# One graph, attention and feed-forward layer on one core: first products of the matrix engine, window counting and output stores rearranged

### What does this kernel compute?

```python
xn = layernorm(x)                                   # x: 1250 nodes x 512, f32; 20000 edges (src, dst), sorted by dst
# GNN: mean of the neighbours
msg   = segment_sum(xn[src], dst); deg = segment_sum(1, dst)
h     = xn @ W_self + (msg / max(deg, 1)) @ W_neigh + b
h     = where(h >= 0, h, 0.01 * h);  gnn = h / max(norm(h), 1e-12)
# linear attention, 8 heads of 64
q, k, v = split(xn @ w_qkv);  qf, kf = elu(q) + 1, elu(k) + 1
kv      = kf^T v;             z = qf . sum(kf)
mix     = (qf kv / (z + 1e-6)) @ w_proj + b_proj
x = x + gnn + mix
# FFN, weights rounded to {-1, 0, 1} x a scale for each group of 128
x = x + bitlinear(silu(bitlinear(xn2, w_gate)) * bitlinear(xn2, w_up), w_down)   # xn2 = layernorm(x)
```

### What does the change do?

Five edits. (1) TensorE multiplies a 128x128 identity by itself 48 times, into a bank not yet in use, as soon as the identity is there, ahead of the first transposes. (2) The K product of the first tile goes through all four chunks pass by pass (high x high, low rows x high weights, high rows x low weights), each pass waiting for its own operand. (3) VectorE reads a word of the windows where it is first used, in place of two words in each of ten steps of the Q and PROJ stages. (4) Window 0 has five rounds of its own in PROJ steps 3 to 7; its rest is in step 8, window 1 in step 9, window 2 and on in NEIGH steps 0 to 9. (5) The output leaves in twelve stores of one block each: ten from SyncE's queue, two (the second and fourth block of the last chunk) from ScalarE's.

```diff
--- before.py
+++ after.py
@@ -245,6 +245,7 @@
         T_BANK, K_BANK, V_BANK, ACC_BANK = 0, 2, 4, 6
         EDGE_BANK, RANGE_BANK = 0, 1
         ATT_BANK = 4
+        WARM = 48
         A_BANK, S_BANK = 6, 4
 
         def cols(i):
@@ -259,11 +260,11 @@
             n = w % WPT
             return cnt[q][w // WPT % CNT_PAIRS][:, :, n * WD:(n + 1) * WD]
 
-        SPLIT_FIRST, SPLIT_ROUNDS = 3, 4
-        MIX_WINDOWS = {SPLIT_FIRST + SPLIT_ROUNDS: 0, 8: 1, 9: 2}
+        SPLIT_FIRST, SPLIT_ROUNDS = 3, 5
+        MIX_WINDOWS = {SPLIT_FIRST + SPLIT_ROUNDS: 0, 9: 1}
         HEAD_LEAD = 2
-        P_WINDOWS = 3
-        LOOP_WINDOWS = P_WINDOWS + NT - 1
+        P_WINDOWS = 2
+        LOOP_WINDOWS = P_WINDOWS + NT
 
         def loop_windows(s):
 
@@ -494,11 +495,12 @@
             for j in range(2, FT):
                 load_t(j)
                 load_td(j)
-            for c in range(CH):
-                out_chunk(sp, c, 0, KC // 2)
-                if c < CH - 1:
-                    out_chunk(sp, c, KC // 2, KC)
-            sp.wait_ge(out_done, 16 * 2 * CH)
+            for c in range(CH - 1):
+                for n in range(KC):
+                    out_chunk(sp, c, n, n + 1)
+            for n in (0, 2):
+                out_chunk(sp, CH - 1, n, n + 1)
+            sp.wait_ge(out_done, 16 * KC * CH)
 
         @block.gpsimd
         def _(pool):
@@ -729,8 +731,7 @@
                     act.wait_ge(ones_set, 1)
                     act.activation(pn[0][:, :, 0:2], ones_f[:, :].unsqueeze(1).to_broadcast([P, NT, 2]), ACT.Copy
                                    ).then_inc(ones_set, 1)
-                if i < NT - 1:
-                    counts_out(P_WINDOWS + i)
+                counts_out(P_WINDOWS + i)
                 if i < P_UNITS:
                     weight_slot(MIX_UNITS + i)
 
@@ -875,7 +876,8 @@
                     down_scaled(t, "d2")
                 if t == 0:
                     std2(NT - 1)
-            out_chunk(act, CH - 1, KC // 2, KC)
+            for n in (1, 3):
+                out_chunk(act, CH - 1, n, n + 1)
 
         @block.vector
         def _(dve):
@@ -1077,8 +1079,13 @@
                 dve.tensor_tensor(pn[1][0:r, i, :], ps[0:r, V_BANK + i % 2, :], pn[0][0:r, i, 2:2 + D].bitcast(F32),
                                   ALU.subtract).then_inc(p_ready, 1)
 
-            words = []
+            words = {}
             turn = [0]
+
+            def load_words(n0, n1):
+                for n in range(n0, n1):
+                    if n not in words:
+                        words[n] = load_word(dve, n)
 
             def pair_rows(w, m, c):
                 dve.tensor_tensor(lo_hot[0:UK, m:m + PAIR, :],
@@ -1097,6 +1104,7 @@
             def head_rows_of(w):
                 if w >= NWIN:
                     return
+                load_words(w // 2, w // 2 + 1)
                 if w == 0:
                     dve.wait_ge(gnn_const, 2)
                 if w >= HEADS:
@@ -1117,6 +1125,7 @@
 
             def tail_rows_of(w):
                 t = w // WPT
+                load_words(2 * t, 2 * t + 2)
                 done = SPLIT_ROUNDS if w == 0 else 0
                 tails = split[0] if w == 0 else dve.snap(tail_rounds(words[w // 2], FIELD * (w % 2) + 8))
                 last = dve.snap(turn[0] + tails)
@@ -1144,8 +1153,8 @@
                         scales()
                 if s == WORDS_AT:
                     windows_out()
-                if WORDS_AT < s <= WORDS_AT + NT:
-                    words.extend(load_word(dve, n) for n in range(2 * (s - WORDS_AT - 1), 2 * (s - WORDS_AT)))
+                if s == WORDS_AT + 1:
+                    load_words(0, 2)
                 if ATT_LAG <= s < NT + ATT_LAG:
                     divide(s - ATT_LAG)
                 if YT_LAG <= s < NT + YT_LAG:
@@ -1169,6 +1178,8 @@
                 head_rows_of(P_WINDOWS + i + HEAD_LEAD)
                 if i >= 1:
                     neighbours_low(i - 1)
+            tail_rows_of(LOOP_WINDOWS)
+            head_rows_of(LOOP_WINDOWS + HEAD_LEAD)
             neighbours_low(NT - 1)
 
             def degree(d):
@@ -1339,6 +1350,15 @@
                                [(lambda q, k=k: left[q][:, k, cols(i)], lambda q, k=k: w_of(blk, q)[:, k, :])
                                 for k in range(KC)], parts, onto)
 
+            def first_rows():
+                for n, (ql, qr) in enumerate([(0, 0), (1, 0), (0, 1)]):
+                    pe.wait_ge(xnT_ready if ql else th_ready, 1)
+                    for k in range(KC):
+                        pe.wait_ge(k_low if qr else kv_high, k + 1)
+                        last = pe.matmul(ps[:, K_BANK, :], xnT[ql][:, k, cols(0)], w_of(K_, qr)[:, k, :],
+                                         start=(n == 0 and k == 0), stop=(n == 2 and k == KC - 1))
+                return last
+
             def kv_accumulate(i):
                 r = ROWS[i]
                 pe.wait_ge(kf_ready, i + 1)
@@ -1375,14 +1395,20 @@
                 pe.matmul(ps[0:1, EDGE_BANK, NWIN:2 * NWIN], wcol[:, 3:4], ident[0:NWIN, 0:NWIN], start=False, stop=True,
                           skip_group_check=True).then_inc(e_row, 1)
 
+            pe.wait_ge(ident_set, 1)
+            for _ in range(WARM):
+                pe.matmul(ps[:, K_BANK + 1, 0:P], ident16[:, :], ident16[:, :], start=True, stop=True, skip_group_check=True)
             pe.wait_ge(consts, 1)
             for s in range(NT + 3):
                 if 2 <= s < NT + 2:
                     i = s - 2
-                    pe.wait_ge(xnT_ready, i + 1)
                     if i >= 2:
                         pe.wait_ge(kf_ready, i - 1)
-                    node_rows(i, K_, K_BANK + i % 2, parts=k_low if i == 0 else None).then_inc(k_done, 1)
+                    if i == 0:
+                        first_rows().then_inc(k_done, 1)
+                    else:
+                        pe.wait_ge(xnT_ready, i + 1)
+                        node_rows(i, K_, K_BANK + i % 2).then_inc(k_done, 1)
                     if i >= 2:
                         pe.wait_ge(v_ready, i - 1)
                     last = node_rows(i, V_, V_BANK + i % 2, parts=v_low if i == 0 else None)
@@ -1532,8 +1558,7 @@
                 node_rows(i, NEIGH_, V_BANK + i % 2).then_inc(p_done, 1)
                 if i < P_UNITS:
                     weight_T(MIX_UNITS + i - 1)
-                if i < NT - 1:
-                    count_window(P_WINDOWS + i)
+                count_window(P_WINDOWS + i)
 
             def self_rows(d):
                 if d < 2:
```

### What does the profiler show before the change?

How to read it: one execution, slowest core, us unless ns; L and a number is a source line. 1 busy time by engine, 2 the same in 40 slices (tenths; PEclk the granted TensorE clock), 3 DMA queues, 4 the chain that set the end, 5 groups by cost and what they waited for, 6 DMA issues and landing times.

```text
span 486.4 us, 9576 instructions
## 1 busy us (share of the span) xinstructions
PE 458.8 (94%) x2748; PEld 389.7 (80%) x2748; DVE 398.0 (82%) x967; ACT 326.3 (67%) x783; POOL 179.1 (37%) x173
## 2 busy tenths in 40 slices
PE   3999999999899799999999999989999999999993
PEld 2788788789776477778887888878999999999983
DVE  5858645476888788896887888789999999999986
ACT  5286465613357868877888885368877887778761
POOL 3319300800400000000000000006899999999993
PEclk9999999999999999999999999999999999999997
DMA  8976332200023422332222211211011111100005
GB/s 309 355 252 216 94 104 64 86 1 2 7 89 100 132 58 79 96 98 67 67 67 73 89 51 34 77 34 55 2 32 34 32 34 33 34 11 3 0 10 203
DMA packets 34026, 38.75 MB, mean 80 GB/s; under 512 B 2350, under 2 KB 23246, under 8 KB 33968
## 3 DMA queue, kind: packets, MB, share of 16 engines
q1 hardware_dynamic: 33696, 37.69, 24.7%
q10 hardware_dynamic: 272, 0.36, 0.2%
HBM read 31.16 MB, written 6.89 MB: 78 GB/s over the span
## 4 chain that ended last, share of the span: by engine, by line
PE 70%; DVE 15%; issue 5%; ACT 5%; DVEq 2%; DMA 1%; SPq 1%
PE ps L1332 25%; PE ps L1624 20%; PE ps L1640 10%; PE ps L1428 5%; PE ps L1552 4%; DVE key_hot L1088 2%; DMA x_sb<-in_x 1%; PE ps L1348 1%; DVE lo_hot L1084 1%; PE ps L1322 1%; PE ps L1484 1%; DVE stats L899 1%; PE ps L1419 1%; DVE xn L912 1%; DVE x_sb L1216 1%
## 5 line engine op out<-in xcount | busy, mean ns | idle before, releaser
L568 POOL TENSOR_TENSOR up_s<-gate_s,up_s 128x512 f32<-128x512 f32 (+2 forms) x33 | 36.1, 1095 | 198.9 <-DVE up_s L1260 198.9
L1624 PE MATMUL ps<-xnT_h,t_w 128*128 128x384 f32 (+2 forms) x264 | 94.1, 357 | 1.2 <-DVE gate_s L1260 0.9
L1624 PE MATMUL ps<-xnT_l,t_w 128*128 128x384 f32 (+2 forms) x264 | 92.8, 352 | 0.0
L577 POOL TENSOR_TENSOR accT<-down_s,accT 128x512 f32<-128x512 f32 (+2 forms) x62 | 68.1, 1100 | 9.9 <-ACT down_s L819 8.8
L1084 DVE TENSOR_TENSOR lo_hot<-iota,edge 125x256 f16<-125x256 f16 x122 | 51.3, 421 | 22.8 <-PE ps L1428 14.0
L1332 PE MATMUL ps<-w_h,xnT_h 128*128 128x512 f32 (+1 forms) x160 | 66.3, 414 | 2.8 <-ACT ps L755 2.2
L1260 DVE SCALAR_TENSOR_TENSOR gate_s<-ps,sc,gate_s 128x512 f32<-128x512 f32 (+2 forms) x99 | 63.7, 644 | 1.1 <-ACT gate_s L819 0.5
L1332 PE MATMUL ps<-w_l,xnT_h 128*128 128x512 f32 (+1 forms) x160 | 63.7, 398 | 0.0
L1260 DVE SCALAR_TENSOR_TENSOR up_s<-ps,sc,up_s 128x512 f32<-128x512 f32 (+2 forms) x99 | 63.6, 642 | 0.0
L1332 PE MATMUL ps<-w_h,xnT_l 128*128 128x512 f32 (+1 forms) x160 | 63.3, 396 | 0.0
L1088 DVE TENSOR_SCALAR key_hot<-iota,edge 125x320 f16<-125x320 f16 x244 | 62.2, 297 | 0.1
(11 more groups left out here) (165 smaller groups left out, 1022.0 us busy)
## 6 DMA issues: line engine op xcount, KB each, us to landing
piece<-in_L_ffn_w_gate SPq DMA_DIRECT2D x11, 256.0 KB, 3.9
piece<-in_L_ffn_w_up SPq DMA_DIRECT2D x11, 256.0 KB, 3.7
piece<-in_L_ffn_w_down SPq DMA_DIRECT2D x11, 256.0 KB, 3.8
raw_f<-in_L_ffn_w_gate SPq DMA_DIRECT2D x11, 256.0 KB, 2.8
raw_f<-in_L_ffn_w_up SPq DMA_DIRECT2D x11, 256.0 KB, 2.9
ternary_gate_up<-t_out SPq DMA_DIRECT2D x22, 128.0 KB, 2.9
raw_f<-in_L_ffn_w_down SPq DMA_DIRECT2D x11, 256.0 KB, 3.1
tb_w<-ternary_gate_up SPq DMA_DIRECT2D x11, 256.0 KB, 2.8
```

The source lines that it names most:

```text
L568: pool.tensor_tensor(up_s[:, full_of(t) % 3, 0:w], gate_s[:, full_of(t) % 2, 0:w], up_s[:, full_of(t) % 3, 0:w], ALU.mult).then_inc(hid_re ...
L577: pool.tensor_tensor(acc_rows(t, slot), down_s[:, (add_turn(t, slot) - 1) % 3, 0:c1 - c0], acc_rows(t, slot), ALU.add).then_inc(added, 1)
L1624: last = pe.matmul(group_rows(t, slot), t_w[:, j % 3, part, n, :], xnT[q][:, n, c0:c1], start=(q == 0), stop=(q == 1))
```

### What were the times without the change?

| | before |
|---|---|
| median of 3 runs | 488.1 us |
| profiled execution: its time, its span | 488.25 us, 486.4 us |
| busy share: PE, DVE, ACT, POOL | 94%, 82%, 67%, 37% |
| chain that ended last: PE, DVE, issue, ACT, DMA | 70%, 15%, 5%, 5%, 1% |
| PE and DVE busy, 109 to 123 us (Q, attention) | 12.37 and 9.69 of 14 us |
| PE and DVE busy, 154 to 170 us (end of PROJ) | 12.25 and 12.85 of 16 us |
| PE and DVE busy, 170 to 212 us (NEIGH) | 41.97 and 36.62 of 42 us |
| PE and DVE busy, 228 to 290 us (loop) | 60.01 and 50.86 of 62 us |

### What happened to the run time?

The edit cost 1.0% of the run time.

The changed kernel takes 492.97 us (median of 6 runs, 492.38 to 493.75) against 487.94 us for the kernel before (median of 6): ratio 1.0101, 95% interval 1.0088 to 1.0114, so 5.0 us or 1.0% slower. Its profiled execution took 492.8 us, with a span of 490.9 us.

What follows compares the result with a forecast made beforehand. The prediction took TensorE as busy nearly throughout, with gains only where it waits. From 488.1 us it took 1.6, 1.2 and 0.9 and added 2.0 for reads in the loop: 486.4 us, range 484.4 to 488.7.

Steps and rivals of the forecast that it cites:

- Start: First K products: identity products bring full rate sooner, but the first accumulation still waits for VectorE's kf; gain 0.
- Attention: Q and attention stage: word reads leave VectorE's chain, so TensorE's 1.63 us wait behind them goes; gain 1.6 us.
- Fifth round of window 0: Window 0 in PROJ: last two rounds built a step apart, waits of 0.89 and 0.32 us go; gain 1.2 us.
- window 2 keeps its waits in its new place: Window 2, moved by the fifth round: its waits stay as they were, so the 1.2 us gain stands.
- Stores: End of kernel: last store has half its bytes, the other block already under way; estimated 0.9 us less.
- Reads in the loop: Loop over destinations: twelve reads, one in three ahead of a TensorE wait; eight of 0.37 us, 2.0 us counted.
- strongest way to the other side: Loop pays 0.45 us per read, 5.4 us, and attention's gain is lost: 491.4 us; slower by over 0.2% given 0.13.
- second condition: Attention stage, in the 491.4 us case: its gain is lost again at the projection's first wait.

### Why was the prediction wrong?

The main cause is the third edit. Of the words that describe the count windows, twelve of twenty are now read in the loop over destinations. Each read occupies VectorE's sequencer, and VectorE's next instruction comes later by it, on a path that TensorE waits for. With these twelve reads alone moved into the loop of the kernel before, it took 493.50 us against 487.92, and its loop 108.33 us against 103.00. With the reads alone put back ahead, the changed kernel fell from 492.97 to 489.33 us. The prediction, 486.4 us, had these reads at 2.0 us.

- **Start, counted as 0: right.** The identity products run from 2.12 to 7.30 us, and the first rows of K then start 0.24 to 0.26 us apart; before, with TensorE idle until 7.12 us, the second to the eighth took 0.43 us from start to start, against 0.23 later. (The Trainium skill, "TensorE: Matmul & The Clock Gate", Part 1, has an idle array at half rate and a busy one at full; the pace in these two traces agrees, while the granted clock on record reads 1.00 for both stretches.) But the chain of x's load, VectorE and ScalarE set the first accumulation of K and V: 24.85 us against 24.96.
- **Attention, counted as 1.6 us less: right, and 1.92.** The reads stood there on VectorE's path, and TensorE's wait of 1.63 us is gone.
- **Fifth round of window 0, counted as 1.2 us less: wrong.** Its two waits do go. But the step "window 2 keeps its waits in its new place" looked at the moved window alone, not at what the shift does to the rest: TensorE, now earlier, waits for a weight block, the neighbour product waits for VectorE, and window 12 comes straight behind window 11, while both need the one tail buffer. With the reads ahead, five rounds take 93.89 us in the projection (PROJ) and neighbour (NEIGH) stages and four take 92.23: a loss of 1.7 us where a gain of 1.2 was counted.
- **Stores, counted as 0.9 us less: not settled.** The tail behind the last output is shorter by some 0.7 us in the mean of the traces, within their scatter, and the stretch from the first FFN product to the end by 0.8; with the start and stores alone the kernel timed at 1.0012 of before (0.9994 to 1.0030).
- **Reads in the loop, counted as 2.0 us more: right in kind, wrong in size, and the step that turned the sign.** It took 0.37 us for a read, let one in three vanish in a wait for TensorE, and discounted the rest. Measured are 5.0 us in the changed kernel and 5.33 us alone, 0.44 us for each of the twelve. Nor did a third vanish: with the twelve alone moved, VectorE's idle time on its own sequencer ahead of the one-hot tiles rose by 7.1 us (8.1 to 15.2), its waits for TensorE fell by only 1.5 (6.0 to 4.5), and the loop grew by 5.33; in the changed kernel those waits fell by 0.2 (6.0 to 5.8). A wait of VectorE for TensorE is little slack where TensorE's own last wait was for VectorE: the loop is one circle through both, and through ScalarE's fill of the bias bank, for which TensorE waits 5.7 us in place of 2.2. The prediction had this case, at 0.45 us for each read, as its strongest way to the other side, with 491.4 us, but gave little chance to it; its price for the loop was close, its second condition, that the gain in attention is lost again, did not come.
- **Reads in NEIGH: left out.** Six words, of windows 4 to 15, are read there. With four rounds in both, the stages PROJ and NEIGH take 92.97 us with reads at first use and 92.23 with reads ahead: 0.7 us. With five rounds it is 1.3 (95.20 against 93.89).

By these sizes: -0.1 - 1.9 + 1.7 + 1.3 + 5.0 - 1.3 - 0.2 (the last two are the stretch behind the last product and the rest of the table) is 4.5 us, the difference of the spans.

The 0.37 us came from the chain's share of the line that reads (line 380), and that share is too small. At one pair of reads in the attention stage of the kernel before, the chain shows (start, us, what), and below it the two loads there:

```profile
117.03 0.33 DVE qfT L1051
...
117.40 0.18 DVEq L380
...
117.68 0.30 DVEq L380
...
L380 DVEq TENSOR_LOAD <-wreg x2: 299/307/315, 117.0 to 117.7; - x2
```

The first load runs beside the instruction that makes qfT, and the chain puts its time down to qfT; of the pair only the second stands under line 380. The three rows of one read add to 0.53 us by their medians in the changed kernel (0.306 + 0.194 + 0.026).

The old place had been free for the twelve: with them taken out of it, and nothing else changed, attention and PROJ with NEIGH took 114.54 us against 114.68. From 124.2 to 141.3 us of the kernel before, where ten of them stand, VectorE shows no wait on its own sequencer at all: it had work queued. The gain in attention (22.45 us with the twelve alone moved, 20.61 with all but the first two words moved) came with the six words ahead of them. With all words but the first two in the projection steps, up to three to a step, the kernel took 489.12 us, the loop paid nothing, and PROJ and NEIGH took 1.4 us more than with the reads ahead. A kernel that moves these six alone was not run.

On the read itself: the Trainium skill, "DMA: Bandwidth & Descriptors", Latency and other measured facts, lists a floor of about 600 ns for a `tensor_load`. By that figure twelve would be 7.2 us, an estimate. The trace names the first row of each read TENSOR_LOAD, and it takes 300 ns at least and 306 in the median, so this case lies below the page's floor; the twelve came to 5.33 us, and the measurement decides.

What stays open: whether the fifth round would pay if window 12 were kept apart from window 11, whether moving the six words alone would, and what the stores are worth.

### What carries over to other kernels?

A read of a run-time value from SBUF into an engine's register occupies that engine's sequencer, and the engine's next instruction waits behind it. Put it where the engine still has work queued that covers it, as these twelve had in the projection, or where the engine waits for something that does not itself wait for it. Before moving it, look at what it costs where it stands. In a stage where two engines release each other in turn, a wait on either side is part of the circle and mostly not slack, so count added time there nearly in full (here 5.33 of 7.1 us). When one step of a schedule is shifted, look at the neighbours that the shift brings together (here two windows on one buffer), and not only at the wait that it removes.

### What did the runs show of the hardware?

A register read that nothing uses cost VectorE nearly as much as one that is used: 5.08 us for twelve (108.08 - 103.00) against 5.33. One read is three rows of VectorE's sequencer: TENSOR_LOAD (0.306 us in the median, up to 0.637), FUSED_REGOPS (0.194) and a check (0.026). At the place shown above it ran beside a VectorE instruction of 0.69 us that had been issued before it, and the next one came 0.62 us later than without the read. In the attention stage the chain showed only part of it, which gave an estimate of 0.37 us.

After a wait of 1.76 us in the loop TensorE's granted clock was 0.52 over the next 3.5 us in the changed kernel; after waits of 1.95 and 2.03 us at the same place in two other kernels it stayed at 1.00.

Single-block stores landed in 1.9 us (median, 177 KB) in the changed kernel where the 354 KB one took 3.5, but in other traces of the same stores the last took up to 3.1, and the old store as little as 2.4.
